# Smaller query groups in the prologue, and projections ahead of the transposes of the probabilities, in a two-layer local-attention kernel on eight cores

**Profile.** The page is one execution under the profiler, slowest core; times in us unless marked ns, Lnnn a source line. Parts: engine busy times, 40 slices in busy tenths (PEclk is TensorE's granted clock), DMA queues, the critical chain, the costliest instruction groups (busy, mean ns, idle before and its releaser), DMA issues.

```text
span 327.0 us, 5451 instructions; the slowest of 8 cores (322.5 to 327.1 us)
## 1 busy us (share of the span) xinstructions
PE 273.6 (84%) x1944; PEld 225.8 (69%) x1944; DVE 206.5 (63%) x544; ACT 154.9 (47%) x359; POOL 164.0 (50%) x156
## 2 busy tenths in 40 slices
PE   0785778666979898978997999989898989897995
PEld 0554754555766777767886899867677767786995
DVE  2157687683647767678476845655757578577571
ACT  1465630441574748465924262383838384932220
POOL 2135732294267675764035348559493946024540
PEclk9998599595899999999998999999999999998999
DMA  6899400000000000005002000340000000000101
GB/s 154 215 313 318 133 4 0 0 1 3 1 0 2 10 0 10 0 9 195 11 8 64 2 0 3 93 165 0 11 0 0 10 1 10 2 9 8 34 0 49
DMA packets 9778, 15.12 MB, mean 46 GB/s; under 512 B 1470, under 2 KB 8267, under 8 KB 9752
## 3 DMA queue, kind: packets, MB, share of 16 engines
q1 hardware_dynamic: 9464, 14.62, 14.6%
q0 software_dynamic: 288, 0.16, 0.5%
HBM read 13.63 MB, written 0.66 MB: 44 GB/s over the span
## 4 chain that ended last, share of the span: by engine, by line
PE 43%; DVE 18%; ACT 15%; POOL 10%; issue 9%; DMA 4%; SPq 1%; POOLq 0%; ACTq 0%; DVEq 0%
PE ps L1058 11%; ACT probs L688 9%; PE ps L906 5%; PE ps L923 5%; PE ps L1068 4%; DMA xq<-x_seq 4%; PE ps L979 3%; PE ps L997 3%; POOL rn L471 3%; POOL w_lo L514 2%; PE ps L941 2%; POOL w_hi L509 2%; PE ps L964 2%; DVE ssum L1315 2%; DVE rowmax L1374 2%
## 5 line engine op out<-in xcount | busy, mean ns | idle before, releaser
L688 ACT ACTIVATE probs<-ps,negmax,rn 128x256 f32<-128x256 f32 x80 | 43.9, 568 | 32.0 <-DVE negmax L1378 32.0
L906 PE MATMUL ps<-attn_hi_sb,xT 128*128 128x512 f32 x128 | 47.0, 425 | 3.7 <-DVE kL L1365 3.7
L471 POOL TENSOR_TENSOR rn<-ssum,minus_half 128x8 f32<-128x8 f32 x21 | 35.2, 1674 | 24.6 <-DVE ssum L1319 24.2
L540 POOL TENSOR_TENSOR hidl<-hid,hidh 114x256 fp32r<-114x256 f32 (+3 forms) x24 | 21.2, 883 | 48.8 <-DVE hidh L1475 48.8
L906 PEld LDWEIGHTS ps<-attn_hi_sb,xT 128*128 128x128 f32 x128 | 25.4, 199 | 12.0 <-DVE kL L1365 5.6
L964 PE MATMUL ps<-ident,probs 128*128 128x128 f32 x160 | 24.1, 281 | 9.9 <-ACT probs L688 9.8
L1058 PE MATMUL ps<-hnTh,w_hi 128*114 128x256 f32 (+3 forms) x96 | 30.8, 320 | 0.6 <-DVE hnTl L1462 0.6
L1058 PE MATMUL ps<-hnTl,w_hi 128*114 128x256 f32 (+3 forms) x96 | 29.7, 309 | 0.0
L1058 PE MATMUL ps<-hnTh,w_lo 128*114 128x256 f32 (+3 forms) x96 | 29.7, 309 | 0.0
L964 PEld LDWEIGHTS ps<-ident,probs 128*128 128x128 f32 x160 | 17.5, 140 | 16.6 <-ACT probs L688 15.5
L1374 DVE TENSOR_REDUCE rowmax<-ps 128x2 f32<-128x512 f32 x40 | 27.3, 682 | 1.7 <-PE ps L954 1.7
(11 more groups left out here) (162 smaller groups left out, 711.9 us busy)
## 6 DMA issues: line engine op xcount, KB each, us to landing
attn_w<-wqkv SPq DMA_DIRECT2D x2, 1536.0 KB, 15.9
w_flat<-w SPq DMA_DIRECT2D x2, 1364.0 KB
w_in<-w SPq DMA_DIRECT2D x2, 570.0 KB
xq<-x_seq SPq DMA_DIRECT2D x2, 512.0 KB, 8.9
attn_w<-wo SPq DMA_DIRECT2D x2, 512.0 KB, 9.5
rows<-rows SPq DMA_DIRECT2D x1, 769.0 KB
xw<-xw SPq DMA_DIRECT2D x1, 768.0 KB, 9.3
state<-x_own SPq DMA_DIRECT2D x1, 768.0 KB, 18.6
```

The costliest lines, as they stand in the source:

```text
L471: pool.tensor_tensor(rn[:, t % 2, c], ssum[:, c], minus_half[:, 0:H], ALU.pow).then_inc(inverted, 1)
L540: pool.tensor_tensor(hidl[0:MW[m], m, 0:width], hid[0:MW[m], m, 0:width], f32(hidh[0:MW[m], m, 0:width]), ALU.subtract).then_inc(hid_lo, 1)
L688: act.activation(probs[:, a, i, :], ps[2 * a + i // 2][:, (i % 2) * D:(i % 2 + 1) * D], ACT.Exp, scale=rn[:, t % 2, H + h:H + h + 1], bias ...
L906: mm = pe.matmul(bank[:, :], xT[:, a, c, at:at + P], wqkv_s[b][:, c, i * INNER:(i + 1) * INNER], start=(c == n == 0), stop=(c == DC - 1 an ...
```

**Timings so far.**

| | before |
|---|---|
| three runs | 329.26, 329.82, 339.33 us |
| profiled execution, its own time | 329.5 us |
| its span, slowest core (all cores) | 327.1 us (322.5 to 327.1) |
| mean granted TensorE clock of the cores | 0.943 to 0.963 of full speed |
| busy: TensorE matmul, weight load | 273.6 us (84%), 225.8 us (69%) |
| busy: VectorE, ScalarE, GpSimd | 206.5 (63%), 154.9 (47%), 164.0 us (50%) |
| chain of work that ended last | TensorE 43%, VectorE 18%, ScalarE 15%, GpSimd 10%, issue 9%, DMA 4% |

**Computes.**

```python
# gated cross attention with a linear kernel, 16 heads of 16
xn = layernorm(x)                                   # eps 1e-5
qh = layernorm(xn @ wq) * gamma + beta              # eps 1e-6
kh, vh = (layernorm(ctx @ w) * gamma + beta for w in (wk, wv))
q_, k_ = relu(qh) + 1e-6, (relu(kh) + 1e-6) * mask
att = (q_ @ (k_.T @ vh)) / (q_ @ k_.sum(tokens) + 1e-6)
# heads are laid out before tokens and then reshaped to (tokens, 256)
x = x + tanh(g_xattn) * layernorm(att @ dense_w + dense_b)
# then, on layernorm(x), two layers of
h = shift_token(x); q, k, v = split(h @ wqkv)       # 8 heads of 64
q, k = rotary(l2norm(q) * qs, l2norm(k) * ks)
o = softmax(8 * q @ k.T, own and previous 128 tokens) @ v
x = x + o @ wo
h = layernorm(shift_token(x)) * lg + lb
a, g = split(h @ w1 + b1); x = x + (a * gelu(g)) @ w2 + b2
# and x1 + tanh(g_ffn) * x at the end
```

**Patch.** In the prologue the eight tiles of x go in four groups of two, in an order of rows that makes the later permutation needless. x is transposed as loaded, not normalised; the mean over the input rows is taken out of wq instead (`wq_c`), and the variance of x enters the variance of the query norm. The relu writes straight into `qTs`; the division takes both channels in one operation, and a reciprocal for two tiles at a time (not shown). The dense bias is set in the output banks by a matmul before the dense product, six matmuls over the identity in place of six over one row. The position tables of layer 1 are loaded apart and scaled on GpSimd in layer 0. In the steps the keys are now projected two tiles ahead (tile 2 in bank 3), turned right after the scores, and k of t + 2 is projected before the probabilities are turned; q of t + 1 is turned before the values are weighed. The other engines' orders follow.

```diff
         def k_bank(t):
-            return ps[5] if t else ps[0]
+            return ps[{0: 0, 2: 3}.get(t, 5)]
...
-            x_view = x_seq.rearrange("(w p) d -> p w d", p=P)
-            sp.dma_start(xq[:, 0:XG, :], x_view[:, 0:XG, :]).then_inc(d_xq[0], 16)
-            sp.dma_start(ident[:, :], ident_in).then_inc(d_ctx, 16)
+            x_view = x_seq.rearrange("(a i m) d -> i a m d", i=2, m=QT)
+            def load_x(k):
+                for i in range(2):
+                    sp.dma_start(xq[i * P // 2:(i + 1) * P // 2, k * XG:(k + 1) * XG, :], x_view[i, :, k * XG:(k + 1) * XG, :])\
+                      .then_inc(d_xq[k], 16)
+            load_x(0)
+            sp.dma_start(ident[:, :], ident_in).then_inc(d_ident, 16)
+            sp.dma_start(xw[:, :, 0:D], xw_in[:, :, 0:D]).then_inc(d_xw, 16)
+            load_x(1)
             sp.dma_start(ctx_sb[:, :], ctx_in).then_inc(d_ctx, 16)
-            sp.dma_start(xw[:, :, :], xw_in).then_inc(d_xw, 16)
-            sp.dma_start(xq[:, XG:QT, :], x_view[:, XG:QT, :]).then_inc(d_xq[1], 16)
+            load_x(2)
+            sp.dma_start(xw[:, :, D:3 * D], xw_in[:, :, D:3 * D]).then_inc(d_xkv, 16)
+            load_x(3)
             sp.dma_start(cols[:, :], cols_in).then_inc(d_cols, 16)
-            sp.dma_start(kv_rows[:, :, :], kv_rows_in.partition_broadcast(CTX)).then_inc(d_rows, 16)
+            sp.dma_start(kv_rows[:, :, :], kv_rows_in.partition_broadcast(CTX)).then_inc(d_kv_rows, 16)
+            sp.dma_start(blocks[:, :, :], blocks_in).then_inc(d_blocks, 16)
             sp.dma_start(rows[:, :], rows_in.partition_broadcast(P)).then_inc(d_rows, 16)
-            sp.dma_start(blocks[:, :, :], blocks_in).then_inc(d_blocks, 16)
...
-            pool.wait_ge(tab_ready, LAYERS)
+            pool.wait_ge(tab_ready, 1)
+            def scale_tables(l):
+                pool.wait_ge(d_tab1, 16)
+                for i in range(2):
+                    scale = row("qk_scale", HD, (l * 2 + i) * HD).unsqueeze(1)
+                    for a in range(2):
+                        ins = pool.tensor_tensor(tab[:, l, :, i, a, :], tab[:, l, :, i, a, :],
+                                                 scale.to_broadcast((P, T, HD)), ALU.mult)
+                ins.then_inc(tab1_ready, 1)
             for l in range(LAYERS):
-                for t in range(1, T):
-                    if t == T - 1:
+                if l:
+                    pool.wait_ge(tab1_ready, 1)
+                    invert_k(l, 1)
+                rotate_keys(l, 1)
+                invert_q(l, 1)
+                invert_k(l, 2)
+                rotate_keys(l, 2)
+                if l:
+                    split_attn(l, (3,))
+                for t in range(1, T - 1):
+                    if t == T - 2:
                         group_rstd(l, 0)
-                    if t > 1 or l:
-                        invert_k(l, t)
-                    rotate_keys(l, t)
-                    invert_q(l, t)
-                    if l and t == 1:
-                        split_attn(l, (3,))
-                    if t in (2, 3):
-                        split_w1(l, 2 * t - 4, W1_PIECES)
-                        split_w1(l, 2 * t - 3, W1_PIECES)
-                    if t == 4:
+                    invert_q(l, t + 1)
+                    if t + 2 < T:
+                        invert_k(l, t + 2)
+                        rotate_keys(l, t + 2)
+                    if t in (1, 2):
+                        split_w1(l, 2 * t - 2, W1_PIECES)
+                        split_w1(l, 2 * t - 1, W1_PIECES)
+                    if t == 3:
                         split_w2(l)
+                    if t == 4 and l + 1 < LAYERS:
+                        scale_tables(l + 1)
...
             def x_in(k):
-                normalise("lnx", k, lambda j: xq[:, XG * k + j, :], lambda j: xn[:, j, :])
-                for i in range(2):
-                    act.wait_ge(xT_ps, 2 * k + i + 1)
-                    act.activation(xnT[:, k, i, :, :], xT_bank(k, i)[:, :].rearrange("p (c t) -> p c t", c=DC), ACT.Copy)\
-                       .then_inc(xT_ready, 1)
+                act.wait_ge(xT_ps, k + 1)
+                act.activation(xT_all[:, :, k * XG * P:(k + 1) * XG * P], xT_bank(k)[:, :].rearrange("p (c t) -> p c t", c=DC),
+                               ACT.Copy).then_inc(xT_ready, 1)
 
             def q_in(k):
-                normalise("lnq", k, lambda j: queries_bank(k, j // 2)[:, (j % 2) * D:(j % 2 + 1) * D], lambda j: qn[:, j, :])
+                normalise("lnq", k, lambda j: ps[k][:, j * D:(j + 1) * D], lambda j: qn[:, k % 2 * XG + j, :])
 
             def q_out(k):
 
-                for i in range(2):
-                    act.wait_ge(xqT_ps, 2 * k + i + 1)
-                    act.wait_ge(d_cols, 16)
-                    a0 = (2 * k + i) * 2 * P // XD
-                    for c in range(DC):
-                        act.activation(reluT[:, c, :, :, a0:a0 + 2 * P // XD],
-                                       xqT_bank(k, i)[:, c * D:(c + 1) * D].rearrange("p (a i m) -> p m i a", i=2, m=QT),
-                                       ACT.Relu, bias=col("q_beta", c), scale=col("q_gamma", c)).then_inc(relu_ready, 1)
+                act.wait_ge(xqT_ps, k + 1)
+                act.wait_ge(d_cols, 16)
+                for c in range(DC):
+                    act.activation(qTs[:, c, k * XG:(k + 1) * XG, :],
+                                   xqT_bank(k)[:, c * D:(c + 1) * D].rearrange("p (j t) -> p j t", j=XG),
+                                   ACT.Relu, bias=col("q_beta", c), scale=col("q_gamma", c)).then_inc(relu_ready, 1)
...
             x_in(0)
             x_in(1)
-            act.wait_ge(d_rows, 32)
+            copy_ctxT()
+            x_in(2)
+            q_in(0)
+            x_in(3)
+            q_in(1)
+            q_out(0)
+            q_in(2)
+            q_out(1)
+            q_in(3)
+            q_out(2)
+            q_out(3)
+            act.wait_ge(d_rows, 16)
             act.activation(tanh_g[:, :], row("gates", 2), ACT.Tanh).then_inc(tanh_done, 1)
-            for k in range(2):
-                q_in(k)
-                q_out(k)
             round_attn(0)
...
                     copy_o(l, t - 1)
-                square_k(l, t + 1)
                 exps(l, t, 0)
+                round_k(l, t + 1)
                 exps(l, t, 1)
                 copy_v(l, t + 1)
+                square_q(l, t + 1)
                 copy_pT(l, t, 0)
+                if t + 2 < T:
+                    square_k(l, t + 2)
                 copy_pT(l, t, 1)
-                square_q(l, t + 1)
-                if t + 2 < T:
-                    copy_hT(l, t + 2)
                 round_q(l, t + 1)
-                round_k(l, t + 1)
+                if t + 3 < T:
+                    copy_hT(l, t + 3)
...
+            def set_dense_b(k):
+                pe.wait_ge(d_rows, 16)
+                for t in range(k * YG, (k + 1) * YG):
+                    pe.matmul(y_bank(t), ident[:, :], row("dense_b", D), start=(t % YG == 0), stop=False)
             def dense():
                 heads = P // ROWS_OF_HEAD
+                pe.wait_ge(d_dense, 16)
                 for t in range(T):
-                    pe.wait_ge(d_dense, 16)
-                    pe.wait_ge(d_rows, 32)
                     pe.wait_ge(attT_ready, t // 2 + 1)
                     for c in range(DC):
                         mm = pe.matmul(y_bank(t),
                                        attT[:, c, t * heads:(t + 1) * heads, :].rearrange("p h a -> p (h a)"),
-                                       dw_sb[:, c, :], start=(c == 0), stop=False)
-                    pe.wait_ge(ones_set, 1)
-                    mm = pe.matmul(y_bank(t), ones[0:1, :], row("dense_b", D, parts=1), start=False, stop=True)
+                                       dw_sb[:, c, :], start=False, stop=(c == DC - 1 and t % YG == YG - 1))
                     mm.then_inc(dense_done, 1)
 
             transposes_x(0)
+            mean_of_weights()
+            transposes_x(1)
+            transposes_context()
             queries(0)
-            transposes_x(1)
+            transposes_x(2)
+            queries(1)
+            transposes_x(3)
             project_context()
-            queries(1)
+            queries(2)
             transposes_q(0)
+            queries(3)
             transposes_q(1)
             key_values()
+            transposes_q(2)
             pe.wait_ge(key_values_ready, 1)
             attend(0)
+            transposes_q(3)
             attend(1)
+            attend(2)
+            attend(3)
+            set_dense_b(0)
+            set_dense_b(1)
+            pe.wait_ge(att_ready, XG * 3)
+            set_dense_b(2)
             transposes_att()
             dense()
...
             def masks_and_scores(l, t):
 
                 add_mask(l, t, 0)
-                add_mask(l, t, 1)
                 if t > 1:
+                    add_mask(l, t, 1)
                     pe.wait_ge(q_hi, q_before(l, t) + 1)
```

(207 more changed lines are left out.)

139 lines of the change are left out of this document (61 added, 78 removed).

**After the run.** Run time went up by 3.3%.

In the first series the changed kernel took 341.0 us (median of 4 runs, 339.65 to 342.02; six executions in all, 339.57 to 342.02) against 334.04 us before (4 runs, 329.26 to 339.33); the ratio is 1.0329, 95% interval 1.0274 to 1.0383: slower. Such a ratio leaves out runs slowed by a low clock, but here each of the six executions of the new kernel had cores at a mean granted clock under 0.88, so it sets them against the faster runs of the old one. A second series on another chip, ten runs of the same kernel, gave 331.78 us, ratio 1.0043, interval 0.9991 to 1.0094: no difference. Both are far from the 309 us forecast.

What follows compares the result with a forecast made beforehand. The prediction took each step to become bound by TensorE's own work, about 15.5 us, and the prologue by a chain with VectorE's remaining work. The sum was 330 - 9 - 3 + 1.5 - 10 = 309 us, range 300 to 319 us.

Steps and rivals of the forecast that it cites:

- The steps: Eight steps: k projected under the exponentials leaves TensorE's own work as bound, 15.5 instead of 17.2 us; 12 us, 10 counted.
- Those 1.4 us of delay: In each step, before the change: the row maxima start 1.4 us late behind VectorE's key sums.
- the forecast mechanism: In the steps: with k projected under the exponentials, a step becomes bound by TensorE's own work, about 15.5 us.
- The prologue: Before layer 0: earlier groups, smaller divisions, last division at 35 instead of 44.7 us; 9 us gained, 2 of it at risk.
- The start of layer 0: Layer 0's start: the projection of k for tile 2, 2.93 us, leaves the chain; net 3 us gained.
- The start of layer 1: Layer 1's start: 1 to 2 us lost, where the projection of k for tile 2 took the same place at full clock.
- The strongest way not to be faster: Whole kernel: new waits hold steps at 17 us, GpSimd's splits take most prologue gain; about 325 us; within 2%: 0.06.

**Why the prediction was wrong.**

The main causes are two. The change as such moved the time by nothing clear of noise (331.78 us, ratio 1.0043, interval 0.9991 to 1.0094, on a second chip), because its new order put VectorE's critical operations beside GpSimd's weight splits, and these collide: with the splits of the feed-forward weights left out (the high parts stand for the low ones, TensorE's matmuls keep number and shape) the new kernel took 315.65 us and the old one 330.04 us. And the first series' 341.0 us came from cores granted 0.81 of TensorE's clock for about 160 us, which adds some 8 to 12 us to a core (335.0 and 337.6 beside 325.4 to 329.4 us in the same execution).

Point by point:

- *The steps, forecast at 15.5 instead of 17.2 us, 10 us in eight.* This is the step of the prediction that failed: that VectorE, busy for 11.53 us of a step, and GpSimd, busy for 12.04, "fit". The two busy times were judged apart. Measured, the eight steps grew from 134.8 to 141.0 us. The product of row maximum and norm took 0.16 us in all 40 cases before, and 0.68 us on average after, up to 2.77 us; where it was long, it ended when a GpSimd operation ended, in all 184 cases over 0.25 us on the eight cores. In the step of tile 4 the first pieces of the two w2 splits (2.33 and 2.89 us) met two products, and it took 21 us instead of 16.7. Before the change the key sums took the start of the row maximum's place, and by the time of the products GpSimd was at its inverse norm, beside which they took 0.16 us. Those 1.4 us of delay that I counted as a gain had shielded the path. Without the splits the forecast mechanism is right for the steps of tiles 2 and 3 (15.2 and 14.5 us, TensorE busy 99%) and not for those of tiles 1 and 4 (16.4 to 17.0 us): the eight took 126.0 us against 132.9 in the old order without the splits, 7 us of the 10 counted.
- *The prologue, forecast at 9 us, in which GpSimd "may delay" the norms.* The terms given, 9.7 us at the last division and 1 us behind it, add up to more than the 9. The first centred tile came 4.5 us earlier. The last division ended at 37.9 instead of 43.4 us (medians of the cores), not at 35: its chain on core 0 (second series) starts with the landing of the query weights at 9.8 us and runs through TensorE to 19.05 us, and only then is it VectorE's work. Behind it four table products took 5.33 us beside GpSimd's splits of the attention weights (eight took 3.83 before) and the first norm waited until these ended at 47.6 us (core 0). That these are the same waits is read from the trace; it was not tried apart.
- *The start of layer 0, 3 us.* Held: 33.2 to 30.3 us.
- *The start of layer 1, 1 to 2 us lost.* Nearly so: 2.1 us to the first row maximum, with the projection of k for tile 2 and the transposes of tile 3 now ahead of the scores; the second scores then wait 2.56 us more for that k.
- *The strongest way not to be faster.* It gave 325 us for new waits that hold each step at 17 us and splits that take back most of the prologue's gain. The steps of tiles 1 to 3 are near that, those of tiles 2 and 3 not for the waits it named (without the splits they fell to 15.2 and 14.5 us), and those of tile 4 went past it. The clock was not thought of at all, though the runs before spread from 329.26 to 339.33 us.

The collision stood in the profile before the change too, where the row maxima start late (core 4, timeline):

```profile
100.80 1.66 POOL L502 TENSOR_TENSOR w_lo<-w_flat,w_hi 128x682 fp32r<-128x682 f32 x1
...
101.61 0.88 DVE L1319 TENSOR_SCALAR ssum<-ssum 128x8 f32<-128x8 f32 x1
...
102.56 1.64 POOL L471 TENSOR_TENSOR rn<-ssum,minus_half 128x8 f32<-128x8 f32 x1
...
103.11 0.16 DVE L1378 TENSOR_TENSOR negmax<-rowmax,rn 128x2 f32<-128x2 f32 x1
```

The small operation on the key sums, 0.17 us in the median, took 0.88 us and ended with GpSimd's split (102.49 and 102.46 us). So half of the 1.4 us was already this wait; with the splits left out of the old kernel it was 0.17 us at this place, and the step of tile 1 took 16.3 us instead of 17.0.

Holding the splits back until the row maxima were done brought nothing (332.39 us), for the same collision then met the splits of the output (up to 2.50 us instead of 0.42). The new prologue alone was worth 0.8% (328.34 us), though in it one key sum operation took 3.4 us beside GpSimd's table scaling; the new steps alone cost 2.6% (interval 0.7 to 4.5%, from two executions).

The Trainium skill, page "SBUF — State Buffer", section "Who interferes with whom", says that a VectorE instruction with two SBUF inputs contends with a GpSimd instruction that reads SBUF, and that a copy, cast or tensor_scalar can contend too, in its two-port modes, where whoever issues first has the shared ports for the whole instruction. The traces agree in the main: the product (two SBUF inputs), the cast of the output and the tensor_scalar on the key sums ended with a GpSimd operation, while the row maximum, which reads PSUM, kept its 0.68 us beside the same operations. They differ for GpSimd's inverse norm, which reads two SBUF tiles and beside which the product took 0.16 us; there the measurement decides. Read beside the diff, which shows which of GpSimd's operations come under the row maxima, this section of the Trainium skill points at the step that failed.

The Trainium skill, page "TensorE: Matmul & The Clock Gate", section "Seeing it yourself", tells of a peak-current limiter that takes a whole die to 13/16 of 2.4 GHz. The level agrees (0.81 granted). But here cores 4 and 5 stood at 0.81 while 6 and 7 of the same die were never there (1.00 from 100 to 120 us, means 0.942 and 0.948), so "whole die" is not what this trace shows.

**What to carry to other kernels.**

Before moving work onto an idle stretch, look not only at how busy each engine is there, but at which VectorE operations with SBUF operands come to run beside which GpSimd operations. A long GpSimd operation cost nothing here where VectorE had slack, and up to what was left of it, or more, on the path. Holding it back moved the collision; only leaving the work out took it away. Shorter pieces or another engine were not tried, and pieces back to back may not help: a row of them, 0.7 to 0.9 us each, held one operation for 3.4 us. And before a ratio between two kernels is believed, compare cores at the same granted clock: here 3.3% were clock alone.

**What the runs showed of the hardware.**

- GpSimd's inverse norm (128x8, 1.64 us) did not hold VectorE's product, which took 0.16 us beside it (in the old kernel 76 products, counted over the eight cores, lay wholly inside one); its splits and its rotation of k did, in the new kernel. Without the splits a product took 0.65 us, from 95.00 to 95.65, as the rotation ran from 94.23 to 95.64.
- A 256-number operation on VectorE took up to 2.77 us, seventeen times its usual 0.16 us, as one of GpSimd's splits ran beside it.
- VectorE's operation on the key sums (a tensor_scalar of 128x8, 0.17 us in the median) was not let go at the first gap. In the kernel with the new prologue alone it stood from 131.20 to 134.57 us on core 0, past the ends of four GpSimd operations that ran back to back (131.37, 132.06, 132.89, 133.72), and ended with the fifth (134.54).
- The granted clock of 0.81 came in the run on some cores at about 63 us and went at 223 us. In between core 5 stood at 0.50 (1.2 GHz) four times, from 69, 137, 178 and 219 us, and came back to 0.81 after each, the last time for 1 us.
- The low clock came to cores in pairs (0 and 1, 2 and 3, 4 and 5, 6 and 7). Of 94 executions of the kernels here 32 had cores at a mean of under 0.92, and in all 32, where one core of a pair was, so was the other.
- With the splits held back two of ten executions took 347.3 us with four cores at a mean of 0.79 to 0.81, beside 331 to 333 us in the others. Why the low clock comes on some cores and not on others is open.
